# Where the routing of steps 16 to 19 stands in an attention and expert kernel, and when the first expert's low weights are made

**Trace summary.** How to read it: one execution, slowest core, us unless ns; L and a number is a source line. 1 busy time by engine, 2 the same in 40 slices (tenths; PEclk the granted TensorE clock), 3 DMA queues, 4 the chain that set the end, 5 groups by cost and what they waited for, 6 DMA issues and landing times.

```text
span 578.5 us, 14381 instructions
## 1 busy us (share of the span) xinstructions
PE 538.0 (93%) x5161; PEld 462.9 (80%) x5161; DVE 454.7 (79%) x1214; ACT 327.8 (57%) x728; POOL 261.8 (45%) x346
## 2 busy tenths in 40 slices
PE   6959899999999999998789999999999999999991
PEld 3747677777888887775554799999999999999991
DVE  7565689999999999988646596969697887969660
ACT  3524665566666666665433674839392938475620
POOL 6566777777767677765553012030303021212121
PEclk9978999999999999999889999999999999999997
DMA  3698767686656666651112505233343324130000
GB/s 113 156 234 233 205 194 212 176 249 173 179 155 183 170 172 176 184 167 40 38 56 76 164 9 148 93 117 119 111 129 101 137 83 155 38 129 16 23 21 13
DMA packets 55061, 74.42 MB, mean 129 GB/s; under 512 B 8211, under 2 KB 47370, under 8 KB 54416
## 3 DMA queue, kind: packets, MB, share of 16 engines
q1 hardware_dynamic: 48400, 60.19, 36.9%
q0 software_dynamic: 5248, 12.66, 6.7%
q10 hardware_dynamic: 1344, 0.66, 0.5%
HBM read 28.47 MB, written 19.10 MB: 82 GB/s over the span
## 4 chain that ended last, share of the span: by engine, by line
PE 55%; DVE 24%; issue 8%; DMA 5%; ACT 4%; POOL 2%; POOLq 0%; SPq 0%; ACTq 0%; DVEq 0%
PE M L702 14%; PE S L1326 6%; PE C L1326 6%; PE PV L864 6%; PE C L752 5%; PE PV L1347 5%; DVE wel L1358 4%; PE S L772 4%; DVE acc L1419 3%; PE M L644 3%; DVE xne L1368 2%; DVE xl L1381 2%; DMA qs<-nm 2%; ACT hh L1259 2%; DVE mx L950 2%
## 5 line engine op out<-in xcount | busy, mean ns | idle before, releaser
L1218 POOL DMA_INDIRECT out_dram<-ys,xs x40 | 39.7, 993 | 205.7 <-DVE ys L1401 183.1
L540 ACT ACTIVATE pt<-C 128x512 f32<-128x512 f32 x128 | 76.1, 596 | 57.4 <-PE C L752 48.0
L480 POOL TENSOR_SCALAR_AFFINE_SELECT pt<-pt 128x512 f32<-128x512 f32 x128 | 81.3, 643 | 37.1 <-ACT pt L540 36.2
L950 DVE TENSOR_REDUCE mx<-S 128x4 f32<-128x512 f32 x128 | 86.9, 681 | 5.5 <-PE S L772 5.3
L1434 DVE TENSOR_TENSOR hl<-gl,hh 128x258 fp32r<-128x258 f32 (+1 forms) x128 | 62.7, 492 | 34.6 <-ACT hh L1259 31.6
L1266 ACT ACTIVATE gl<-S,biases 128x384 f32<-128x384 f32 (+1 forms) x64 | 33.9, 531 | 53.7 <-PE S L1326 52.8
L1259 ACT ACTIVATE hh<-gl 128x258 fp32r<-128x258 f32 (+1 forms) x128 | 59.3, 470 | 0.0
L864 PE MATMUL PV<-pt,va 128*32 128x128 f32 x1024 | 55.2, 289 | 2.9 <-ACT os L550 1.5
L772 PE MATMUL S<-ks,qs 128*128 128x128 bf16 x512 | 50.7, 222 | 5.0 <-DVE mx L950 4.3
L1347 PE MATMUL PV<-weh,hh 128*128 128x256 f32 x192 | 54.8, 285 | 0.0
L1347 PE MATMUL PV<-weh,hl 128*128 128x256 f32 x192 | 54.0, 281 | 0.0
(11 more groups left out here) (198 smaller groups left out, 1668.3 us busy)
## 6 DMA issues: line engine op xcount, KB each, us to landing
w_raw<-in_L_ffn_W_dram SPq DMA_DIRECT2D x32, 512.0 KB, 5.2
qs<-qp SPq DMA_DIRECT2D x96, 128.0 KB, 2.5
ks<-kp SPq DMA_DIRECT2D x92, 128.0 KB
rows_of_slots<-w_raw SPq DMA_DIRECT2D x6, 877.5 KB
xs<-rows_of_slots SPq DMA_DIRECT2D x7, 650.0 KB
out_dram<-h SPq DMA_DIRECT2D x16, 256.0 KB
b2t<-in_L_ffn_b_dram SPq DMA_DIRECT2D x8, 128.0 KB, 6.1
ks<-os SPq DMA_DIRECT2D x3, 256.0 KB, 4.9
```

The source lines that it names most:

```text
L480: pool.affine_select(out=buf[:, :, :], in_=buf[:, :, :], compare_op=ALU.is_ge, fill=0.0, base=0, pattern=[[0, 4], [1, S]], channel_multipl ...
L540: act.activation(pt[u % 4][:, :, :], bC[u % 2][:, :].rearrange("p (j t) -> p j t", j=4), ACT.Exp, scale=SCALE).then_inc(a_exp, 1)
L950: dve.tensor_reduce(mx[g.slot][:, 4 * (u % QUADS):4 * (u % QUADS) + 4, u // QUADS], bS[u % 2][:, :].rearrange("p (j t) -> p j t", j=4), AX ...
```

**Old kernel.**

| what | value |
|---|---|
| median of three runs | 578.17 us (577.82 to 579.55) |
| the profiled execution, own time | 580.21 us |
| its span in the trace | 578.5 us |
| TensorE, VectorE, ScalarE, GpSimd busy | 538.0, 454.7, 327.8, 261.8 us |
| granted TensorE clock, 240 to 260 us | 1.00 |
| granted TensorE clock, 260 to 280 us | 0.93 |
| granted TensorE clock, 280 to 300 us | 0.81 |
| granted TensorE clock, 300 to 320 us | 1.00 |

**Task.**

```python
h = take(weight, x)                              # 32 sequences of 128 tokens, D = 256
h = h + attention(layernorm(h), q, k, v, o)      # 16 heads of 16
xf = layernorm(h).reshape(4096, 256)
scores = softmax(xf @ wg)                        # 8 experts
top1 = argmax(scores); combine_w = scores[top1]
rank = cumsum(one_hot(top1))[top1] - 1           # the token's place with its expert
valid = rank < 641
slot = where(valid, top1 * 641 + rank, trash)
buf[slot] = xf
y = gelu(buf @ W1 + b1) @ W2 + b2                # per expert, 256 -> 1024 -> 256
h = h + where(valid, y[slot], 0) * combine_w
```

**Change tried.** In steps 16 to 19 the count product goes from unit 1 to unit 5, ahead of the output projection, whose second half then waits for the count to be read from the shared bank. `place` and `weigh`, in this order, go from behind the first maxima to behind those of unit 5, ahead of the residual add. The exponentials go from behind unit 0 to behind unit 3. In the expert phase VectorE waits for a mark that GpSimd sets behind its last scatter, makes four of the eight low pieces, and makes the other four when the rows of the first expert are turned.

```diff
@@ scalar
+                def route_exp(g):
+
+                    wait(act, v_dl, g.times(1, 1))
+                    wait(act, p_rs2, g.times(1, 1))
+                    for b in range(GB):
+                        last = act.activation(ex[:, b, :], dl[:, b, :], ACT.Exp,
+                                              scale=h[:, GB * g.off + b, D + 2:D + 3])
+                    last.then_inc(a_ex, 1)
...
                 scores(0)
-                if g5:
-                    wait(act, v_dl, g5.times(1, 1))
-                    wait(act, p_rs2, g5.times(1, 1))
-                    for b in range(GB):
-                        last = act.activation(ex[:, b, :], dl[:, b, :], ACT.Exp,
-                                              scale=h[:, GB * g5.off + b, D + 2:D + 3])
-                    last.then_inc(a_ex, 1)
-
+                if g5 and not NG <= i < NG + 4:
+                    route_exp(g5)
                 values(g4, 1)
...
+                if g5 and NG <= i < NG + 4:
+                    route_exp(g5)
                 scores(4)
@@ tensor
-                wait(pe, v_base, g.back(3).times(1, 2))
+                wait(pe, v_base, g.back(3 if i < NG else 4).times(1, 2))
                 pe.transpose(bM2[0:GB * H, 0:S], mx[g.slot][:, :, :].rearrange("p h b -> p (h b)"), identf[:, :]
                              ).then_inc(pe_mT, 1)
+
+            def ranks(g, i):
+
+                wait(pe, v_oh, g.times(1, 1))
+                wait(pe, a_V[1], min(i, NG))
+                wait(pe, v_lg, g.times(1, 1))
+                pe.matmul(bM2[:, 0:E], trib[:, :], oh[:, 0, :], start=True, stop=True)
+                pe.matmul(bM2[:, E:2 * E], trib[:, :], oh[:, 1, :], start=True, stop=False)
...
+                pe.matmul(bM2[:, 2 * E:3 * E], onesb[:, :], oh[:, 1, :], start=False, stop=True
+                          ).then_inc(pe_rk, 1)
...
+                    g = group(n, i - 5)
+                    if g and s == 5 and NG <= i < NG + 4:
+                        wait(pe, a_nm, min(i - 1, NG))
+                        ranks(g, i)
                     g = group(n, i - 4)
                     if g and s == 5:
                         wait(pe, a_oth, g.times(1, 1))
                         wait(pe, v_otl, g.times(1, 1))
                         wait(pe, a_nm, g.times(1, 3) if group(n, i - 2) else NG)
                         for b in range(GB):
+                            if b == 1:
+                                wait(pe, v_base, g.times(1, 1))
                             last = passes(value_bank(b)[:, 0:D + E],
...
                     g = group(n, i - 5)
-                    if g and s == 1:
-
-                        wait(pe, v_oh, g.times(1, 1))
-                        wait(pe, a_V[1], g.times(1, 5) if group(n, i - 1) else NG)
-                        wait(pe, v_lg, g.times(1, 1))
-                        pe.matmul(bM2[:, 0:E], trib[:, :], oh[:, 0, :], start=True, stop=True)
...
+                    if g and s == 1 and not NG <= i < NG + 4:
+                        ranks(g, i)
@@ vector
                 maxima(0)
-                if g5:
+                if g5 and not NG <= i < NG + 4:
                     weigh(g5)
                 maxima(1)
-                if g5:
+                if g5 and not NG <= i < NG + 4:
                     place(g5)
...
                 maxima(5)
+                if g5 and NG <= i < NG + 4:
+                    place(g5)
+                    weigh(g5)
                 if g4:
                     wait(dve, pe_O, g4.times(1, 1))
@@ vector, expert phase
             e0 = expert(0, 0)
-            for c in range(PIECES):
+            dve.wait_ge(p_ones, 1)
+            for c in range(PIECES // 2):
                 split(e0, c)
             for j in range(4):
                 normalise(e0, j)
...
             turned(e0, 2)
+            for c in range(PIECES // 2, PIECES):
+                split(e0, c)
```

More of the change, by code:

```diff
@@ L730, in turn_maxima @@
                 wait(pe, v_kr, g.times(1, 3) if group(n, i) else NG)
-                wait(pe, v_base, g.back(3).times(1, 2))
+                wait(pe, v_base, g.back(3 if i < NG else 4).times(1, 2))
                 pe.transpose(bM2[0:GB * H, 0:S], mx[g.slot][:, :, :].rearrange("p h b -> p (h b)"), identf[:, :]
                              ).then_inc(pe_mT, 1)
+            def ranks(g, i):
[4 more added lines that the diff above has]
+                pe.matmul(bM2[:, E:2 * E], trib[:, :], oh[:, 1, :], start=True, stop=False)
+                pe.matmul(bM2[:, E:2 * E], onesb[:, :], oh[:, 0, :], start=False, stop=True)
+                pe.matmul(bM2[:, 2 * E:3 * E], onesb[:, :], oh[:, 0, :], start=True, stop=False)
+                pe.matmul(bM2[:, 2 * E:3 * E], onesb[:, :], oh[:, 1, :], start=False, stop=True
+                          ).then_inc(pe_rk, 1)
             V_SLOT = {1: (3, 3), 2: (4, 5)}
```

**After the run.** Run time went down by 1.4%.

The kernel takes 570.6 us after the change (568.66 to 570.78, 4 runs) against 578.0 us before (577.0 to 579.55, 4 runs): ratio 0.986, 95% interval 0.9832 to 0.9888, so 7.4 us less. The profiled execution took 570.78 us with a span of 569.0 us, 9.5 us shorter than the span of before.

What follows compares the result with a forecast made beforehand. The prediction took a chain of waits alternating between VectorE and TensorE, not one full engine, to bound steps 16 to 19. Sum: 578.2 - 6.5 - 1.0 + 0.5 = 571.2 us, range 567.0 to 575.5.

Steps and rivals of the forecast that it cites:

- Routing out of the chain: Steps 16 to 19: routing moved into VectorE's wait for the output projection; 1.0, 1.5, 2.3 and 1.7 us, 6.5 us gained.
- the 2.3 us from the sums of the routing to the reciprocal: Step 18, VectorE: routing from 285.75 to the second value half's reciprocal at 288.06 leaves the path; 2.3 us gained.
- The clock: TensorE's output projection, 1.53 us at full clock, 2.54 at low: with fewer stops one of two slow ones recovers, 1.0 us.
- Scatters of the last group but one: Step 19: group 14's scatters come last, just ahead of the power of group 15; 0.5 us given back.
- Low weights: First expert's eight pieces, 4.91 us: four fit before its rows land, four while TensorE fills four banks; counted as nothing.
- strongest way to the slower side: Residual add held, TensorE's clock low through all four steps, four late pieces (2.5 us) hold the first expert; about 580.5 us.

**Why the prediction of the total held, and which of its steps did not.**

The forecast was 571.2 us, and 570.6 us were measured (578.0 before, ratio 0.986 with 0.9832 to 0.9888). The main cause is what it named: in steps 17 to 19 the sums and row numbers of the routing stood on VectorE ahead of the reciprocal on which the transposes, the output projection and the residual add depend, and now they stand where VectorE waited for the projection. That made 4.3 of the 8.5 us found between the two traces. The routing alone, without the change to the low weights, took 573.66 us against 578.65; the low weights alone took 576.47. Those gains, 5.0 and 2.2 us, add up to about the whole, 7.4, though the intervals leave 4.0 to 9.8 for the one and 1.2 to 4.3 for the other. The parts of the sum were off both ways and the errors cancelled: that the total came so close is luck in part.

- **Routing out of the chain: 6.5 us forecast, 4.5 in the traces.** With the kernel before held at full clock by idle products, step 17 took 13.49 us, step 18 11.50 and step 19 10.31; in the kernel after they took 12.08, 10.55 and 8.34. So step 17 gave 1.4 us (forecast 1.5), step 19 gave 2.0 (1.7), and step 18 only 1.0 (2.3). In step 16, 1.0 was forecast and 0.16 seen (13.18 to 13.02 us); with its routing left where it was, step 16 took 13.19.
- **Why step 18 gave less.** The forecast counted the 2.3 us from the sums of the routing to the reciprocal as if the next engine were free. The timeline of the kernel after, all engines, shows the new waits:

```profile
281.63 1.04 POOL L416 DMA_INDIRECT rows_of_slots<-h,pos  x1 [0.19 <-POOL h L504]
...
282.42 0.26 DVE L985 RECIPROCAL rec<-M 128x16 f32<-128x16 f32 x1 [0.86 <-PE M L728]
...
282.69 1.81 POOL L480 TENSOR_SCALAR_AFFINE_SELECT pt<-pt 128x512 f32<-128x512 f32 x3
...
283.39 0.43 PE L878 MATMUL PV<-pt,va 128*32 128x128 f32 x8 [1.01 <-POOL pt L480]
```

  The reciprocal now waits 0.86 us for the transposes ahead of it, and TensorE stands 1.01 us for a mask that GpSimd makes behind its power and a scatter. The transposes of the quotient (the weighted values times that reciprocal), next in TensorE's order, start at 283.98, 0.85 us after their input was there. And the moved work held the residual add: beside two masks of GpSimd (286.19 to 287.42) two operations of the placing took 0.46 and 0.56 us, where they took 0.16 and 0.17 in step 19, and the add followed at 288.05 without a wait. In steps 17 and 19 the add starts 0.33 and 0.31 us behind the start of the projection's last product; by that it could have started at 287.83 here, so the delay is 0.2 us, by estimate.
- **Why step 16 gave nothing much.** The quotient came 0.9 us earlier (8.56 to 7.67 us behind the residual add of step 15), but VectorE went from placing and weighing straight into the residual add without waiting, and the projection stopped between its halves for the count to be read. From the quotient to the add it then took 5.35 us instead of 4.62. In this step VectorE had no wait that could hold the routing: 0.82 us before, for 1.6 us of work.
- **The clock: 1.0 us forecast, 2.3 to 3.2 in the traces.** The forecast expected one of two slow projections to recover. At the low clock everything on TensorE was slow, the transposes of step 18 (1.11 us against 0.61) and the products around them too. With only the stops filled, step 17 fell from 14.65 to 13.49 us and step 18 from 13.50 to 11.50, and that kernel took 576.52 us against 578.65, 2.1 us less. The smaller figure of the traces, 2.3, comes from another execution with the routing where it was, in which the clock was full again ahead of the projection of step 17 and that step took 13.73 us. The clock followed the stops: before, it was 0.81 in the stretch from 280 to 300 us, and full in the kernel after. But the moved routing does not secure it: in the profiled execution of it alone, the granted clock fell to 0.50, the lower level of 1.2 GHz, behind the 1.01 us stop of step 18, and that step took 12.99 us; with the stop filled it took 10.56. The whole change, and the change without step 16, had the same stop and kept the clock in their profiled executions. How often it falls is open.
- **Scatters of the last group but one, now behind the projection of step 19: 0.5 us lost forecast, 0.46 measured**, from the residual add of step 19 to the last row numbers (4.79 to 5.25 us), by the reason given: GpSimd makes the power of the last group behind them.
- **Low weights: nothing forecast, 0.9 to 1.3 us in the traces.** The forecast only asked whether the pieces fit, and missed what they did to the scatters beside them. The last two scatters took 1.37 and 1.50 us on GpSimd with VectorE's pieces beside them and 0.97 each without, and the last one landed 2.5 us behind its start instead of 3.0 to 3.4. From the last row numbers to the rows of the first expert it took 8.53 to 8.91 us in the four kernels that make eight pieces there, and 7.57 to 7.66 in the three that make four. The four late pieces cost nothing that shows: from the first expert rows to the first product it took 3.52 us before and 3.56 after.

The Trainium skill, "SBUF — State Buffer", section "SBUF: two separate sides", says that VectorE and GpSimd share a pair of ports as an exclusive lock, and that a VectorE operation with two inputs in SBUF takes it against a GpSimd operation that reads SBUF. The low weights are subtractions of two SBUF tensors, and the trace agrees in direction: 0.97 us without them, 1.37 and 1.50 beside them. That the ports are the way it happens is argued, as no run here separates them from anything else that the two engines share.

The forecast's strongest way to the slower side was that the moved work holds the residual add, that TensorE stops elsewhere at the low clock through all four steps, and that the four late pieces hold the first expert. The first happened in steps 16 and 18 and cost less than was gained there, the second in step 18 of one execution, the third not at all.

**What to carry to other kernels.**

Work that stands ahead of a critical result in an engine's order can be moved into that engine's own wait, where the wait is as long as the work: a wait of 3.15 us held it in step 17, one of 0.82 us in step 16 did not. The gain is bounded by the next wait behind it, so follow the chain with the moved work gone and look which engine is late then. When the granted clock drops inside the stage, price every TensorE instruction of the stage at both levels, not the one group that stands out, and test the clock by itself with idle products in the stops, over several executions. Check what runs beside a GpSimd scatter when the scatter is on the path.

**What the runs showed of the hardware.**

- The clock can go either way behind the same stop: with the same TensorE instructions up to there, the group behind the 1.01 us stop of step 18 took 0.65 us in one execution, and the granted clock was 0.50 for the next 6 us; in another it took 0.43 us at full clock. Ahead of the fall TensorE's timeline of that step shows two stops, of 0.54 us (to 281.69) and 1.01 us (to 283.90). The Trainium skill, "TensorE: Matmul & The Clock Gate", section "A second HAM failure mode: psum-queue depth-cycling", tells of frequent short stops between groups of matmuls at which the clock swings between its two levels; the fall here agrees with that, with stops in which TensorE waited for another engine.
- VectorE was slow beside GpSimd too: the small placing operation with two SBUF inputs, 0.17 us in steps 19 and 20 before, took 0.53 us in step 17, from 273.81, while GpSimd made a mask from 273.68 to 274.32, and 1.12 us in step 18, from 286.53, while GpSimd made three masks from 286.38 to 288.39. That of step 18 stood on the chain that ended last.
